# The last layer of a two-layer decoder written out batch by batch, with its weights prepared in the first stage

## The chip, the cores and the metric

One core of a Trainium2 chip runs the whole program. The metric is the device time of one execution in microseconds (us), and lower is better. A core has five engines that run their own instruction streams and meet only at semaphores: TensorE (PE: matmuls and transposes), VectorE (DVE), ScalarE (ACT), GpSimd (POOL) and SyncE (SP), which here issues every DMA. Engines compute on SBUF, an on-chip memory of 128 partitions; TensorE writes to PSUM, a second on-chip memory that VectorE and ScalarE read.

## What is computed

The input is 16 batches of 256 tokens with 256 channels. Two layers follow, each of an attention, a cross attention and a feed-forward part, and behind each of the six a residual and a layer norm. The change touches only the last of the six, and a stretch of the first in which some of its work is put:

```python
def _L1_ffn_ref(x, w1, b1, w2, b2, gamma, beta):
    def act_quant(x):
        scale = 127.0 / jnp.clip(jnp.max(jnp.abs(x), axis=-1, keepdims=True), EPS, None)
        return (jnp.clip(jnp.round(x * scale), -128.0, 127.0), scale)
    def weight_quant(w):
        scale = 1.0 / jnp.clip(jnp.mean(jnp.abs(w)), EPS, None)
        return (jnp.clip(jnp.round(w * scale), -1.0, 1.0), scale)
    def qlinear(x, w, b):
        xq, sx = act_quant(x); wq, sw = weight_quant(w)
        return jnp.einsum('bsd,hd->bsh', xq, wq) / (sx * sw) + b
    h = layernorm(x, gamma, beta)
    h = qlinear(h, w1, b1)                    # 256 -> 1024
    h = jax.nn.gelu(h, approximate=False)
    return qlinear(h, w2, b2)                 # 1024 -> 256
x = _layernorm(x + _L1_ffn_ref(x, ...))
```

Every token needs two maxima (over its 256 normed channels, and over its 1024 values behind the gelu) before its values can be rounded for the two products. The weights become -1, 0 or 1, by one mean for each matrix.

## The kernel before

The tokens stay in SBUF all through, in `x_all`: two tiles of 128 tokens by 256 channels for each batch (NT = 2, B = 16). Five stages run one behind the other, each a block that begins and ends with all engines meeting: `phase_attention` (from 0 to about 283 us), the cross attention, `fake_quant_ffn`, the self attention with the second cross attention, and `ternary_ffn`, the last layer, from about 1704 us on. At the end of a stage GpSimd clears that stage's semaphores.

`ternary_ffn` has two blocks. The first is a prologue: SP loads the two weight matrices (1 MB each) and then seven broadcast rows (`b1`, and `b2`, `gamma`, `beta` once for each tile), VectorE sums the sizes of the weights (L1697), GpSimd adds the sums over the partitions with a `partition_all_reduce` (L1714), and VectorE scales and clips the weights to -1, 0, 1 in two passes for each matrix (L1707, L1709).

The second block goes through the batches in steps. In step n VectorE has, in this order: the bias of the first product of batch n, out of PSUM (`y`, L1732); the first norm of batch n+1 (`normed`, L1749); the last norm of batch n-2, back to `x_all` (`finish`, L1737); the maximum, step, scale and undo factor for the gelu of batch n (`scales`: L1752, L1754, L1756, L1757); the same four for `h` of batch n+1, and its rounding (`x_round`, L1775); the residual of batch n-1 (`z`, L1781) with its statistics (L1784, L1787); the statistics of x of batch n+2 (L1741, L1744). ScalarE has the gelu (L1800), four copies of the transposed gelu out of PSUM (`g_t`, 512 columns each, L1807), one of the transposed x (`x_t`, L1810) and the rounding of the gelu (`g_round`, L1814). TensorE turns the rounded gelu of batch n-1 (L1828), runs its second product (`down_bank`, L1834), turns x of batch n+1 (L1840) and runs its first product (`hid_bank`, L1848). GpSimd multiplies by gamma and adds beta (`h`, L1865, L1867), adds `b2` to x (`x_b2`, L1871), and makes the inverse square roots of both norms (`rstd`: L1856 adds eps, L1858 raises to the power -1/2). Most tiles have one buffer. The steps from 3 on run in a hardware loop (`Fori`) of two steps a turn, and addresses and semaphore values follow the loop's register; the steps before and behind it are written out. SP stores each batch when its `finished` semaphore says so.

In `phase_attention` steps n = -3 to 18 are written out. `w_raw` holds the weights of the first feed-forward part, which VectorE scales and rounds in steps 0 to 5 and TensorE turns in steps 1 to 9 (`turn_weight`); from then on nobody uses it. The change works in steps 10 to 17 of this stage.

## Time and profile before

| what | us |
|---|---|
| median of three timed executions | 1946.09 |
| lowest and highest of them | 1935.46, 1955.7 |
| the profiled execution: its own time | 1947.35 |
| its span, from the first to the last instruction | 1945.6 |
| last layer, from its first instruction (1704.1) to the end of the span | 241.5 |

The page gives each engine's busy time, and its busy share in 40 slices of 48.6 us as a digit (9 is 90% or more). Over the span TensorE is busy for 84%, VectorE for 63%, ScalarE for 53%, GpSimd for 24%; the last five slices are the last layer. "Idle before, releaser" is time in which the engine of a row waited, and what ended the wait. PEclk is the clock that TensorE was granted, as a share of 2.4 GHz.

### The profile page before, as it was taken

The numbers are of one execution on the slowest core, as the hardware profiler recorded it, in microseconds if no ns is written. First come the engines' busy times: TensorE is split into PE (matmuls) and PEld (weight loads), VectorE is DVE, ScalarE is ACT, GpSimd is POOL, SyncE is SP. The second block draws the span as 40 slices with busy tenths as digits, with TensorE's granted clock in tenths as the row PEclk, the third lists the DMA queues.
The fourth block names the chain that finished last, engine by engine and source line by source line (L and its number), as shares of the span: only waits on it lengthen the run. The fifth ranks groups of instructions, "written<-read, shape, count | busy, mean of one in ns | idle before, by whom it ended". The sixth has DMA issues, their size and how long they took to land. (4 is left out here: it accounts for less than half of the span.)

```text
span 1945.6 us, 38928 instructions
## 1 busy us (share of the span) xinstructions
PE 1634.5 (84%) x15019; PEld 1091.4 (56%) x15028; DVE 1223.3 (63%) x2269; ACT 1026.5 (53%) x1570; POOL 465.5 (24%) x508
## 2 busy tenths in 40 slices
PE   5999947999984999997959999997999999416665
PEld 4777726566652444445846666665667776204443
DVE  7875415577752439875627567674656665149997
ACT  4878712666660349664214466654356665215665
POOL 2255450034334000000310012122002222414443
PEclk9999975899995999998979899998689998758888
DMA  3232226466521000000024444444345542120000
GB/s 115 90 96 75 79 64 137 103 160 146 144 84 35 0 1 0 1 1 0 1 53 78 81 79 91 80 75 101 79 119 140 134 135 78 59 71 17 22 22 28
DMA packets 235628, 139.64 MB, mean 72 GB/s; under 512 B 113984, under 2 KB 234560, under 8 KB 235456
## 3 DMA queue, kind: packets, MB, share of 16 engines
q1 hardware_dynamic: 235456, 137.26, 28.4%
q8 instruction: 119, 1.95, 0.4%
q14 instruction: 53, 0.43, 0.1%
HBM read 76.92 MB, written 60.29 MB: 71 GB/s over the span
## 5 line engine op out<-in xcount | busy, mean ns | idle before, releaser
L566 ACT ACTIVATE self_probs<-self_bank 128x512 f32<-128x512 f32 x512 | 268.6, 601 | 107.0 <-PE self_bank L474 105.7
L700 DVE TENSOR_REDUCE self_neg_max<-self_bank 128x2 f32<-128x512 f32 x256 | 158.9, 683 | 116.3 <-PE self_bank L482 116.2
L700 DVE TENSOR_REDUCE shared_neg_max<-self_bank 128x2 f32<-128x512 f32 x256 | 160.2, 681 | 103.3 <-PE self_bank L482 103.3
L700 DVE TENSOR_REDUCE cross_neg_max<-cross_bank 128x2 f32<-128x512 f32 x256 | 160.4, 682 | 84.5 <-PE cross_bank L482 84.0
L1343 PE MATMUL ffn_banks<-ffn_x_turned,up_turned 128*128 128x512 f32 x384 | 166.2, 593 | 0.0
L566 ACT ACTIVATE cross_probs<-cross_bank 128x512 f32<-128x512 f32 x256 | 134.0, 600 | 54.7 <-PE cross_bank L474 54.7
L482 PE MATMUL cross_bank<-cross_rows 16*128 16x256 f32 x1024 | 146.8, 453 | 6.3 <-DMA cross_rows<-turned 6.3
L482 PE MATMUL self_bank<-shared_k_rows,shared_rows 16*128 16x256 f32 x1024 | 141.5, 438 | 9.7 <-DMA shared_rows<-shared_rows_turned 9.1
L474 PE MATMUL cross_bank<-cross_rows 17*128 17x256 f32 x1024 | 137.7, 417 | 10.7 <-ACT cross_probs L566 4.7
L474 PE MATMUL self_bank<-self_rows 17*128 17x256 f32 x1024 | 132.3, 399 | 7.1 <-DMA shared_w_k<-in_L_xattn_w_kv_dram 3.5
L482 PE MATMUL self_bank<-self_rows 16*128 16x256 f32 x1024 | 134.3, 406 | 4.4 <-DMA self_rows<-self_rows_turned 4.4
L474 PE MATMUL self_bank<-shared_rows,shared_k_rows 17*128 17x256 f32 x1024 | 134.5, 411 | 4.1 <-ACT self_probs L566 2.2
L1343 PEld LDWEIGHTS ffn_banks<-ffn_x_turned,up_turned 128*128 128x128 f32 x384 | 72.5, 190 | 89.7 <-issue 87.2
L474 PEld LDWEIGHTS cross_bank<-cross_rows 17*128 17x128 f32 x1024 | 94.4, 196 | 49.7 <-issue 33.8
L1513 DVE TENSOR_REDUCE ffn_peaks<-ffn_gate 128x2 f32<-128x1024 f32 x72 | 87.3, 1213 | 55.2 <-ACT ffn_gate L1402 55.2
L474 PEld LDWEIGHTS self_bank<-self_rows 17*128 17x128 f32 x1024 | 88.8, 186 | 42.4 <-issue 33.5
L474 PEld LDWEIGHTS self_bank<-shared_rows,shared_k_rows 17*128 17x128 f32 x1024 | 92.8, 193 | 34.8 <-issue 22.3
L482 PEld LDWEIGHTS cross_bank<-cross_rows 16*128 16x128 f32 x1024 | 97.9, 213 | 9.7 <-DMA cross_rows<-turned 6.7
L1041 ACT ACTIVATE phase_probs<-phase_banks 128x768 f32<-128x768 f32 x128 | 93.2, 810 | 16.5 <-PE phase_banks L959 16.3
L482 PEld LDWEIGHTS self_bank<-shared_k_rows,shared_rows 16*128 16x128 f32 x1024 | 94.1, 206 | 13.3 <-DMA shared_rows<-shared_rows_turned 9.5
L482 PEld LDWEIGHTS self_bank<-self_rows 16*128 16x128 f32 x1024 | 86.3, 188 | 7.3 <-DMA self_rows<-self_rows_turned 4.6
L1142 DVE TENSOR_SCALAR phase_theta<-phase_banks,phase_rates 128x256 f32<-128x256 f32 x128 | 59.3, 535 | 47.2 <-PE phase_banks L992 47.2
(236 smaller groups left out, 3443.0 us busy)
## 6 DMA issues: line engine op xcount, KB each, us to landing
phase_heads<-phase_heads_t SPq DMA_DIRECT2D x16, 512.0 KB, 2.8
turned<-cross_xc_t SPq DMA_DIRECT2D x16, 512.0 KB, 5.6
cross_rows<-turned SPq DMA_DIRECT2D x64, 128.0 KB, 3.9
cross_heads<-cross_heads_t SPq DMA_DIRECT2D x16, 512.0 KB, 4.7
self_rows_turned<-self_qk_t SPq DMA_DIRECT2D x16, 512.0 KB, 3.0
self_rows<-self_rows_turned SPq DMA_DIRECT2D x64, 128.0 KB, 4.1
shared_heads<-self_heads_t SPq DMA_DIRECT2D x16, 512.0 KB, 3.0
x_all<-in__x_dram SPq DMA_DIRECT2D x16, 256.0 KB, 3.7
```

Of the source, the lines that this page charges most:

```text
L474: mm = nc.tensor.matmul(bank("scores", n * H + h)[:, cols], keys[:, part], q_rows[r:r + ROWS_IN, n % 4, quad, :], start=True, stop=True)
L482: mm = nc.tensor.matmul(bank("plain", u * H + i)[:, cols], q_rows[r:r + DH, u % 4, quad, part], k_rows[r:r + DH, u % 4, 0 if shared else q ...
L566: nc.scalar.activation(probs[:, half, h % 8, :], bank("scores", n * H + h)[:, :], ACT.Exp, scale=exp_scale).then_inc(exp_done, 1)
L700: nc.vector.tensor_reduce(neg_max[:, u % 2, plain_head(i), :], bank("plain", u * H + i)[:, :].rearrange("p (t s) -> p t s", t=NT), AXX, AL ...
L1041: nc.scalar.activation(probs[:, half, at:at + 2, :], banks[:, at:at + 2, 0:W], ACT.Exp, scale=(2.0 * DH) ** -0.5).then_inc(exp_done, 1)
L1142: last = nc.vector.tensor_scalar(theta[:, which, quad, :], banks[:, BANK[name], i * S:i * S + S], rates[:, at:at + 1], rates[:, 2 * QUADS ...
L1343: mm = nc.tensor.matmul(pair_of(job)[:, i % 2, :], w[:, dt, m * P:m * P + P], x_turned[:, dt, c * CHUNK:c * CHUNK + CHUNK], start=(dt == 0 ...
L1513: nc.vector.tensor_reduce(peaks[:, k - 1, 2 * q:2 * q + 2], from_, AXX, ALU.max, apply_absolute_value=True).then_inc(done, 1)
```

## The change

1. **The weights in stage 1.** In steps 10 and 11 SP loads both matrices into the space of `w_raw`. VectorE sums their sizes in steps 12 and 13, TensorE adds the sums over the partitions by a product with a matrix of ones in step 14, VectorE makes mean and reciprocal in step 15 (`take_mean`) and rounds each matrix in three passes in steps 16 and 17 (`ternary`). SP writes them as bf16 to DRAM; the means stay in SBUF. The last layer loads 512 KB for each matrix. Its prologue block, with the `partition_all_reduce`, is gone; four rows are loaded instead of seven, and GpSimd and VectorE repeat them over the tiles by their addresses.
2. **Unrolled and deeper.** The steps n = -4 to 18 are all written out, and most tiles have two, three or four buffers. The last layer is one block.
3. **One set of scales for two maxima.** `look(n)` takes the maximum of `h` of batch n+2 and of the gelu of batch n into one tile of four columns, and makes one step and one reciprocal of them. The undo factors go to GpSimd (`undo_scales`).
4. **Norms.** The first norm goes from VectorE to ScalarE as x times rstd plus a shift that GpSimd makes. The rounding of `h` goes from VectorE to ScalarE (`round_x`). The last norm goes from VectorE to GpSimd (`finish`).
5. **PSUM.** `g_bank` is copied in two pieces of 1024 columns instead of four of 512.

```diff
@@ phase_attention, SP
+                if n in (10, 11):
+                    name = ("w1", "w2")[n - 10]
+                    w = last_weights[name]
+                    sp.wait_ge(w_turned, 9)
+                    sp.dma_start(w_last[:, n - 10, :].rearrange("p (k f) -> p k f", f=w.shape[1]), w.rearrange("(k p) f -> p k f", p=P)).then_inc(last_in, 16)
...
+            for i, name in enumerate(("w1", "w2")):
+                sp.wait_ge(w_ternary, 5 + 3 * i)
+                sp.dma_start(last_ready[name], w_three[:, i, :]).then_inc(w_saved, 16)
+            sp.wait_ge(w_saved, 16 * 2)
@@ phase_attention, TensorE
-                        wait(pe, w_moved, min(n - 1, 9))
+                        wait(pe, w_moved, 10 if n > 14 else min(n - 1, 9))
...
+                if n == 14:
+                    pe.wait_ge(w_summed, 2)
+                    pe.wait_ge(set_up, 6)
+                    nc.tensor.matmul(banks[:, 7, 0:2], ones[:, :], w_sums[:, :], start=True, stop=True).then_inc(w_totalled, 1)
@@ phase_attention, VectorE
+                if n in (12, 13):
+                    sum_sizes(n - 12)
+                if n == 15:
+                    take_mean()
+                if n in (16, 17):
+                    ternary(n - 16)
@@ ternary_ffn, ScalarE
+            for n in range(FIRST, LAST + 1):
+                if in_range(n):
+                    gelu(n)
+                if in_range(n - 1):
+                    move_g(n - 1, 0)
+                if in_range(n + 1):
+                    move_x(n + 1)
+                if in_range(n + 3):
+                    norm(n + 3)
+                if in_range(n - 1):
+                    move_g(n - 1, 1)
+                if in_range(n):
+                    round_g(n)
+                if in_range(n + 2):
+                    round_x(n + 2)
@@ ternary_ffn, GpSimd
+                nc.gpsimd.tensor_tensor(undo[:, n % 4, cols], step_size[:, n % 2, cols], w_mean[:, cols], ALU.mult).then_inc(undone, 1)
...
+                for t in range(NT):
+                    nc.gpsimd.tensor_scalar(shift[:, u % 2, t:t + 1], moments1[:, u % 3, t, 0:1], rstd1[:, u % 2, t:t + 1], -1.0, ALU.mult, ALU.mult).then_inc(rstd1_done, 1)
...
+                for t in range(NT):
+                    nc.gpsimd.tensor_scalar(x_tile(u, t), z[:, u % 3, t, :], moments2[:, u % 3, t, 0:1], rstd2[:, u % 2, t:t + 1], ALU.subtract, ALU.mult).then_inc(finished, 1)
...
+            for n in range(FIRST, LAST + 1):
+                if has_scales(n - 1):
+                    undo_scales(n - 1)
+                if in_range(n + 3):
+                    spread(n + 3)
+                if in_range(n - 1):
+                    add_bias(n - 1)
+                if in_range(n - 3):
+                    finish(n - 3)
+                if in_range(n - 2):
+                    spread2(n - 2)
+                if in_range(n + 3):
+                    affine(n + 3)
@@ ternary_ffn, VectorE, look(n)
+                if in_range(n + 2):
+                    dve.wait_ge(h_done, 2 * (n + 3))
+                    last = nc.vector.tensor_reduce(peak[:, n % 2, 0:NT], h[:, (n + 2) % 3, :, :], AXX, ALU.max, apply_absolute_value=True)
+                if in_range(n):
+                    dve.wait_ge(gelu_done, (n + 1) * NT)
+                    last = nc.vector.tensor_reduce(peak[:, n % 2, NT:2 * NT], g[:, n % 2, :, :], AXX, ALU.max, apply_absolute_value=True)
+                last.then_inc(peaked, 1)
+                dve.wait_ge(peaked, n + 3)
+                nc.vector.tensor_scalar(step_size[:, n % 2, cols], peak[:, n % 2, cols], EPS, 1.0 / QUANT, ALU.max, ALU.mult).then_inc(sized, 1)
+                dve.wait_ge(sized, n + 3)
+                nc.vector.reciprocal(scale[:, n % 2, cols], step_size[:, n % 2, cols]).then_inc(scaled, 1)
```

VectorE's rows for one full step of the last layer before the change, from the bias to the rounding of `h` (the residual and four rows of statistics follow):

```order
L1732 SCALAR_TENSOR_TENSOR ternary_y<-ternary_hid_bank,ternary_x_undo,ternary_b 128x1024 x2
L1749 TENSOR_SCALAR ternary_normed<-x_all,ternary_moments,ternary_rstd 128x256 x2
L1737 TENSOR_SCALAR x_all<-ternary_z,ternary_moments,ternary_rstd 128x256 x2
L1752 TENSOR_REDUCE ternary_g_peak<-ternary_g 128x2
L1754 TENSOR_SCALAR ternary_g_step<-ternary_g_peak 128x2
L1756 RECIPROCAL ternary_g_scale<-ternary_g_step 128x2
L1757 TENSOR_SCALAR ternary_g_undo<-ternary_g_step,ternary_w_mean 128x2
L1752 TENSOR_REDUCE ternary_x_peak<-ternary_h 128x2
L1754 TENSOR_SCALAR ternary_x_step<-ternary_x_peak 128x2
L1756 RECIPROCAL ternary_x_scale<-ternary_x_step 128x2
L1757 TENSOR_SCALAR ternary_x_undo<-ternary_x_step,ternary_w_mean 128x2
L1775 TENSOR_SCALAR ternary_x_round<-ternary_h,ternary_x_scale 128x256 x2
```

And a whole step of VectorE now (lines are those of the changed kernel):

```order
L1922 SCALAR_TENSOR_TENSOR ternary_y<-ternary_hid_bank,ternary_undo,ternary_b 128x1024 x2
L1930 SCALAR_TENSOR_TENSOR ternary_z<-ternary_down_bank,ternary_undo,ternary_x_b 128x256 x2
L1934 BN_STATS ternary_stats<-ternary_z 128x6 x2
L1937 BN_AGGR ternary_moments<-ternary_stats 128x2 x2
L1957 TENSOR_REDUCE ternary_peak<-ternary_h 128x2
L1960 TENSOR_REDUCE ternary_peak<-ternary_g 128x2
L1963 TENSOR_SCALAR ternary_step_size<-ternary_peak 128x4
L1965 RECIPROCAL ternary_scale<-ternary_step_size 128x4
L1943 BN_STATS ternary_stats<-x_all 128x6 x2
L1946 BN_AGGR ternary_moments<-ternary_stats 128x2 x2
```

The rounding of `h`, both norms, two undo factors, one step and one reciprocal have left VectorE; the residual stands ahead of the maxima.

GpSimd's rows for one full step before:

```order
L1865 TENSOR_TENSOR ternary_h<-ternary_normed,ternary_gamma 128x512
L1867 TENSOR_TENSOR ternary_h<-ternary_h,ternary_beta 128x512
L1871 TENSOR_TENSOR ternary_x_b<-x_all,ternary_b 128x512
L1856 TENSOR_TENSOR ternary_var<-ternary_moments,eps 128x2
L1858 TENSOR_TENSOR ternary_rstd<-ternary_var,minus_half 128x2
L1856 TENSOR_TENSOR ternary_var<-ternary_moments,eps 128x2
L1858 TENSOR_TENSOR ternary_rstd<-ternary_var,minus_half 128x2
```

And GpSimd's step now:

```order
L1854 TENSOR_TENSOR ternary_undo<-ternary_step_size,ternary_mean 128x4
L1857 TENSOR_TENSOR ternary_var<-ternary_moments,eps 128x2
L1859 TENSOR_TENSOR ternary_rstd<-ternary_var,minus_half 128x2
L1868 TENSOR_SCALAR ternary_shift<-ternary_moments,ternary_rstd 128x1 x2
L1874 TENSOR_TENSOR ternary_x_b<-x_all,ternary_b 128x512
L1880 TENSOR_SCALAR x_all<-ternary_z,ternary_moments,ternary_rstd 128x256 x2
L1857 TENSOR_TENSOR ternary_var<-ternary_moments,eps 128x2
L1859 TENSOR_TENSOR ternary_rstd<-ternary_var,minus_half 128x2
L1893 TENSOR_TENSOR ternary_h<-ternary_normed,ternary_gamma 128x512
L1895 TENSOR_TENSOR ternary_h<-ternary_h,ternary_beta 128x512
```

Seven instructions have become twelve: the undo factor, two shifts and two tiles of the last norm are new. ScalarE's new step is in the diff: its new instructions are `norm` and `round_x`, two of 256 columns each.

## Rows read from the trace of the kernel before

**Rows 1.** The page: the span, and VectorE's busy tenths in 40 slices

```profile
span 1945.6 us, 38928 instructions
DVE  7875415577752439875627567674656665149997
```

**Rows 2.** Windows: us, busy (xcount) of PE, PEld, DVE, ACT, POOL, PEclk, DMA, GB/s

```profile
1700.00:1721.00 21.00, 0.00 (x0) 0.00 (x0) 10.06 (x11) 0.00 (x0) 0.41 (x1) 0.50 0.55 163
1815.00:1840.00 25.00, 15.32 (x88) 10.32 (x88) 23.74 (x53) 15.24 (x19) 11.20 (x14) 0.86 0.06 21
```

**Rows 3.** Timeline, start of the last layer: start, us, engine, line, [idle before <-releaser]

```profile
1704.13 0.06 DVE L1692 MEMSET ternary_total<- 128x2 f32 x1 [10.61 <-PEq L47]
...
1714.74 0.41 POOL L1714 PARTITION_ALL_REDUCE ternary_total<-ternary_sums  x1 [17.62 <-DVE ternary_sums L1697]
...
1728.42 0.19 POOL L1856 TENSOR_TENSOR ternary_var<-ternary_moments,eps 128x2 f32<-128x2 f32 x1 [13.27 <-issue]
...
1734.83 1.11 PE L1840 MATMUL ternary_x_bank<-ident,ternary_x_round 128*128 128x128 f32 x4 [43.23 <-DVE ternary_x_round L1775]
...
1735.74 0.19 POOL L1856 TENSOR_TENSOR ternary_var<-ternary_moments,eps 128x2 f32<-128x2 f32 x1 [2.86 <-DVE ternary_moments L1744]
...
1736.01 0.71 POOL L1858 TENSOR_TENSOR ternary_rstd<-ternary_var,minus_half 128x2 f32<-128x2 f32 x1
...
1738.65 1.28 DVE L1732 SCALAR_TENSOR_TENSOR ternary_y<-ternary_hid_bank,ternary_x_undo,ternary_b 128x1024 f32<-128x1024 f32 x1 [3.00 <-PE ternary_hid_bank L1848]
```

**Rows 4.** Timeline, end of the last layer: first bias of batch 15, last norm

```profile
1923.60 2.48 DVE L1732 SCALAR_TENSOR_TENSOR ternary_y<-ternary_hid_bank,ternary_x_undo,ternary_b 128x1024 f32<-128x1024 f32 x2 [0.91 <-PE ternary_hid_bank L1848]
...
1939.88 0.74 DVE L1737 TENSOR_SCALAR x_all<-ternary_z,ternary_moments,ternary_rstd 128x256 f32<-128x256 f32 x2 [1.09 <-POOL ternary_rstd L1858]
```

**Rows 5.** Lines of the last layer: forms xcount | busy us, mean ns | idle before

```profile
L1807 ACT ACTIVATE ternary_g_t<-ternary_g_bank,ternary_magic 128x512 bf16<-128x512 f32 x64 | 41.1, 680 | 8.0 <-PE ternary_g_bank L1828 8.0
...
L1814 ACT ACTIVATE ternary_g_round<-ternary_g,ternary_magic,ternary_g_scale 128x1024 f32<-128x1024 f32 x32 | 37.8, 1229 | 0.2 <-DVE ternary_g_undo L1757 0.2
L1752 DVE TENSOR_REDUCE ternary_g_peak<-ternary_g 128x2 f32<-128x2048 f32 x16 | 36.4, 2276 | 1.4 <-ACT ternary_g L1800 1.4
L1800 ACT ACTIVATE ternary_g<-ternary_y 128x1024 f32<-128x1024 f32 x32 | 33.8, 1057 | 14.7 <-DVE ternary_y L1732 13.3
L1737 DVE TENSOR_SCALAR x_all<-ternary_z,ternary_moments,ternary_rstd 128x256 f32 (+1 forms) x32 | 25.0, 823 | 2.2 <-POOL ternary_rstd L1858 2.2
...
L1749 DVE TENSOR_SCALAR ternary_normed<-x_all,ternary_moments,ternary_rstd 128x256 f32 (+1 forms) x32 | 11.6, 406 | 7.3 <-POOL ternary_rstd L1858 7.3
L1775 DVE TENSOR_SCALAR ternary_x_round<-ternary_h,ternary_x_scale 128x256 f32<-128x256 f32 x32 | 9.8, 351 | 0.6
...
L1856 POOL TENSOR_TENSOR ternary_var<-ternary_moments,eps 128x2 f32<-128x2 f32 x32 | 6.2, 194 | 87.7 <-DVE ternary_moments L1787 67.3 <-issue 13.3 <-DVE ternary_moments L1744 6.2
```

**Rows 6.** Timeline of VectorE and GpSimd side by side, then the tile g_step (ns min/median/max)

```profile
1806.07 2.27 DVE L1752 TENSOR_REDUCE ternary_g_peak<-ternary_g 128x2 f32<-128x2048 f32 x1
1806.08 1.27 POOL L1867 TENSOR_TENSOR ternary_h<-ternary_h,ternary_beta 128x512 f32<-128x512 f32 x1
...
1923.71 1.28 POOL L1871 TENSOR_TENSOR ternary_x_b<-x_all,ternary_b 128x512 f32<-128x512 f32 x1
...
L1754 DVE TENSOR_SCALAR ternary_g_step<-ternary_g_peak x16: 169/226/1155, 1745.1 to 1929.5; 128x2 f32<-128x2 f32 x16
```

**Rows 7.** Lines: the same last norm on GpSimd, in the stage before the last layer

```profile
L662 POOL TENSOR_SCALAR x_all<-self_z,shared_mean_var,shared_rstd 128x256 f32<-128x256 f32 x32 | 38.8, 1221 | 1.7
```

**Rows 8.** Timeline of VectorE in stage 1, steps 12, 13 and 17

```profile
210.19 3.71 DVE L1142 TENSOR_SCALAR phase_theta<-phase_banks,phase_rates 128x256 f32<-128x256 f32 x8 [4.81 <-PE phase_banks L992]
...
227.46 0.69 DVE L1184 TENSOR_TENSOR phase_z<-phase_banks,x_all 128x512 f32<-128x512 f32 x1 [7.81 <-PE phase_banks L977]
...
269.37 0.69 DVE L1184 TENSOR_TENSOR phase_z<-phase_banks,x_all 128x512 f32<-128x512 f32 x1 [4.76 <-PE phase_banks L977]
```

**Rows 9.** DMA issues: KB each, median us from issue to landing

```profile
ternary_b<-in_L_ffn_b_dram SPq DMA_DIRECT2D x1, 512.0 KB, 8.5
```

More of the change, by code:

```diff
@@ L1613, in _, with ternary_ffn @@
             norm(CHUNKS - 1)
[L1616 removed]
+def ternary_ffn(nc, x_all, consts, weights, ready_weights, y_dram):
     ident = consts["ident"]
+    w_mean = ready_weights["mean"]
     HID = weights["w1"].shape[1]
```

452 lines of the change are left out of this document (232 added, 220 removed).

## The prediction, made before the changed kernel ran

> **What bounds the kernel now.** Five stages run one behind the other, so I first ask which stages the change reaches. The page's 40 slices show the last layer as VectorE's last five digits, 4, 9, 9, 9, 7: this is the one stretch of the program in which VectorE is full for long [rows 1]. The windows say it in numbers. Between 1815 and 1840 us VectorE is busy for 23.74 of 25 us, ScalarE for 15.24, TensorE for 15.32 at a mean granted clock of 0.86, GpSimd for 11.20, and DMA is nearly idle [rows 2]. So VectorE sets the pace there. The pace: the bias of batch 0 starts at 1738.65 and that of batch 15 at 1923.60 [rows 3, 4]. Fifteen batches in 184.95 us are 12.33 us each.
>
> The timeline of the start shows the rest. The last layer's first instruction is at 1704.13, the first bias 34.5 us later [rows 3]. VectorE works only 10.06 us of the first 21, on sums and roundings of weights, and no other compute engine does anything but one all-reduce [rows 2]. Behind it GpSimd stands for 13.27 us with nothing the profile names as releaser ("issue"), about half of it behind the block's start; its first `var` comes at 1728.42 and everything waits for it [rows 3].
>
> The end: from the bias of batch 15 to the end of the last norm (1939.88 + 0.74 = 1940.62) there are 17.0 us, and 5.0 us more to the end of the span, in which the last store lands [rows 1, 4]. In sum 1704.1 + 34.5 + 15 x 12.33 + 17.0 + 5.0 = 1945.6, the span.
>
> **The new pace, engine by engine.** A share of 25 us in the window, times 12.33, is an engine's work for one batch: VectorE 11.7, ScalarE 7.5, TensorE 7.6, GpSimd 5.5 [rows 2].
>
> VectorE loses the last norm (25.0/16 = 1.56), the first norm (11.6/16 = 0.73), the rounding of `h` (9.8/16 = 0.61), all [rows 5], and two undo factors, one step and one reciprocal, taken as 0.2 each after the least `g_step` [rows 6]: 3.7 us. That leaves 8.0. Since neighbouring durations overlap a little, the saving in start-to-start time is somewhat smaller, about 3.3, which gives 8.4. I take 8.4.
>
> One thing is added. `g_step`, a VectorE tensor_scalar of two columns, takes 169 ns at best but 1155 at worst [rows 6], and `x_all` takes 823 ns in the mean where `normed`, an instruction of the same kind and size, takes 406 [rows 5]. Such an instruction waits for what GpSimd is doing. GpSimd will be nearly always in the middle of an instruction of some 1.2 us, so the one tensor_scalar left in a step waits half of that, 0.6. VectorE: 9.0 us.
>
> ScalarE gains four instructions of 256 columns. The trace has 1229 ns for 1024 columns and 680 for 512 [rows 5]; the same step down again gives 0.41, in all 1.6. The copies of `g_bank` become two of 1024 (2 x 1.2) instead of four of 512 (2.6): 0.2 saved. ScalarE: 7.5 + 1.6 - 0.2 = 8.9 us.
>
> GpSimd gains the last norm, 2 x 1.22 [rows 7], one undo factor and two shifts. No row shows a GpSimd tensor_scalar of one column; the nearest are `var` with 0.19 for two columns [rows 5] and the norm with 1.22 for 256 [rows 7]. I take 0.2, since it is as small as `var`; the upper end would add 2.0. That makes 5.5 + 2.4 + 0.6 = 8.5 of busy time in twelve instructions, between which it needs about 0.07 us each, as between `var` and `rstd` (1735.74 + 0.19 to 1736.01) [rows 3]: 9.3 us.
>
> TensorE has the same work, 7.6 us, and may gain clock, since its pauses shorten. It stays covered, unless it runs at 1.2 GHz throughout.
>
> So three engines stand close together: GpSimd 9.3, VectorE 9.0, ScalarE 8.9. **Do the waits between them allow this?** The tightest ring within a step: gelu of batch n (2 x 1.06), maximum of it (2.28), step and reciprocal (1.0 with the wait for GpSimd), while ScalarE copies `g_bank`, `x_t` and `g_bank` and makes `norm` (1.2 + 0.7 + 0.8 + 1.2 = 3.9) [rows 5]. The scale is there 5.4 us after the gelu's start and ScalarE asks for it after 6.0: no wait. The second copy of `g_bank` needs TensorE's eight transposes, 1.1 us if they run at twice the speed of the four that took 1.11 at the start [rows 3]; these lie beside `x_t` and `norm`. With 2 us for the first product behind them it is ready some 6.7 us after the gelu's start, just when VectorE has done its statistics. GpSimd's affine needs ScalarE's `norm` of the same step, at 4.9 us, and then has 9.3 us of its own until it asks again. Everything fits, with less than 1 us to spare in each place. VectorE lost 5% of the window to such places before, with one engine full; three nearly full engines will lose at least as much. 9.3 x 1.05 gives **9.8 us** for each batch; 9.3 and 10.4 are the ends of this case.
>
> At one place a rule speaks against the change. The windows show no general blocking between VectorE and GpSimd: the 2.27 us maximum ran beside a 1.27 us multiplication or addition of GpSimd and both took their usual time, and so did the 2.48 us bias pair beside GpSimd's 1.28 us [rows 4, 6]. Only instructions like `g_step` and `x_all` were stretched. The Trainium skill (Perfetto Trace Analysis, Optimizing Scalar/DVE Operations) warns that moving work between VectorE and GpSimd "might not help", because they share a port that one of them holds for a whole instruction. By that warning taken for every instruction the two engines' times would add up; by the trace only the tensor_scalar pays. Its page SBUF — State Buffer (Who interferes with whom) draws the line where the rows do: reductions, and instructions with one input in SBUF and outside the two-port modes, do not contend.
>
> **The start.** The first instruction stays at 1704.1, since the stages ahead of it end as before. VectorE's statistics of batch 0 need no weights, 1.05 us; GpSimd's `var`, `rstd` and shifts 1.5 [rows 3]; ScalarE's norm 0.8: 1707.5. The affine then waits for the four rows. Of the old loads, the 512 KB row `b1` landed 8.5 us after its issue behind 2 MB of weights [rows 9]; now 1.4 MB are ahead of the last row, so I take about 6 us, 1710. Affine 2 x 1.27 [rows 6]: 1712.6. ScalarE has the norm of batch 1 ahead of the rounding of batch 0, and that norm needs GpSimd's next 1.5 us: the rounding is done at 1715.7. From the start of the transposes to the first bias it took 3.8 us (1734.83 to 1738.65) [rows 3]: bias of batch 0 at 1719.4. I take GpSimd's wait of 13.27 us as belonging to the all-reduce or to the second block, both gone. If it comes back at the block's start, that is 2 to 6 us.
>
> **The end.** The last norm moves to GpSimd, 2 x 1.22 instead of 0.74 (+1.7). `g_bank` in pieces of 1024 puts one more copy (0.5) and one more group of transposes (1.1) on the last batch's path, and the rounded gelu queues behind whole copies on ScalarE (+1.2): 17.0 becomes 21.5.
>
> **Stage 1.** In steps 12 and 13 VectorE stood idle for 4.81 and 7.81 us waiting for TensorE [rows 8]; a sum of sizes takes 2.3 us, the old prologue's 10.06 us of work having two of them [rows 2]. The three passes in step 17 (about 3.8) go into the 4.76 us before the residual of that step [rows 8]. What would be late if the cover were gone: `indices` of batch 15, hence ScalarE's sine and exponentials, at 2.3 us. SP's wait for `w_turned` holds the storing of batch 9's heads, which are needed a whole step of about 14 us later. The product with ones and `take_mean` sit between steps 14 and 15 of TensorE's scores: 0 to 1 us. Clearing more semaphores is small. I take +0.5 (0 to 5).
>
> **Sum.** 1704.1 + 15.3 + 15 x 9.8 + 21.5 + 5.0 = 1892.9, plus 0.5 for stage 1: 1893.4 against the span of 1945.6. The profiled execution took 1.75 us more than its span and 1.3 us more than the median, so a median of **1894 us**, 2.7% less. Of the 52 us, 38 come from the pace, 19 from the start, and 4.5 go back at the end.
>
> **Rivals.** *The three engines hold each other up (A2).* Each waits for the others in turn, in-order queues and little slack as above; speaking for it, `g_step`'s 1155 ns, and that shifts or the undo could cost GpSimd up to 1.2 us each. Pace 10.4 to 11.8, say 11.0: 1894 + 15 x 1.2 = 1912.
> *The pace doesn't change (B).* Buffers are deeper, but `g_bank`, `hid_bank` and `down_bank` in PSUM still have one each. If the way from the gelu over copy, transposes, second copy and products were the bound, freeing VectorE would bring nothing, and only the start counts: 1894 + 15 x 2.5 = 1932. Against it: VectorE has 95% of the window, ScalarE waits for it and not the reverse.
> *GpSimd becomes the bound at a price that turns the sign (C).* It decides from a pace of 1894 + 15 (P - 9.8) = 1946, P = 13.3. GpSimd would need 4 us more than I give it. If all its instructions excluded all of VectorE's, the two add up to 8.4 + 9.3 = 17.7 and the time to 2012. The undisturbed pairs [rows 4, 6] speak against it.
> *Better than my bound (D).* GpSimd's gaps are smaller and the statistics run ahead: 9.0, 1882.
>
> **How the numbers follow.** Forecast (9.3 to 10.4, 1886 to 1903) 0.62; A2 0.20; B 0.10; C 0.04; D 0.04. About 1% (19.5 us) is what a measurement of this kernel can tell from no change. Faster by more holds the forecast, A2, D and a fifth of B: 0.88. Within 1%: most of B and a little of C, 0.09. Slower: 0.03. The range 1880 to 1927 takes in D, A2 with its upper end, and a first part of B.
>
> **What would show it.** The windows of the middle of the last layer should have GpSimd busy for over 85%, VectorE and ScalarE for about 90%, at a spacing of the first bias of 9.8 us. The first bias comes about 15 us after the stage's first instruction, at a first `var` of GpSimd within 2 us; a long "issue" wait there would show that the all-reduce wasn't its cause. `step_size` should take 0.2 to 1.3 us. Stage 1 should end within 1 us of where it did. Wrong I would be if a shift costs as much as a norm, if one engine waits for another in every step by over 1 us, or if the bias of batch 0 waits for rows or weights.

## The result, and the profile after

The changed kernel takes **1888.23 us** (median of four executions, 1880.57 to 1894.58) against 1948.84 us for the kernel before on the same chip: ratio **0.970 [0.967, 0.973]**. The forecast was 1894 us, its range 1880 to 1927. The profiled execution took 1880.57 us, 1878.8 of them its span.

| in the profiled execution, us | before | predicted | after |
|---|---|---|---|
| last layer's first instruction | 1704.1 | 1704.6 | 1697.9 |
| from there to the bias of batch 0 | 34.5 | 15.3 | 18.0 |
| pace, from bias to bias | 12.33 | 9.8 | 9.19 |
| from the bias of batch 15 to the end of the last norm | 17.0 | 21.5 | 20.1 |
| from there to the end of the span | 5.0 | 5.0 | 4.9 |
| last layer in all | 241.5 | 188.8 | 180.9 |

The last layer is 60.6 us shorter: 15 x (12.33 - 9.19) = 47 from the pace, 16.5 from the start, and 3 lost at the end.

The page's row of VectorE, to be read beside [rows 1], and the windows of the middle, beside [rows 2] (us, busy time and instructions of PE, PEld, DVE, ACT, POOL, then PEclk, DMA share, GB/s):

```profile
span 1878.8 us, 38579 instructions
DVE  7866633667772345976562767678365667614995
```

```profile
1750.00:1850.00 100.00, 76.93 (x474) 53.99 (x473) 87.87 (x162) 93.59 (x115) 88.26 (x120) 0.85 0.09 30
```

VectorE was full for 95% of a window of before, with ScalarE at 61% and GpSimd at 45%. Now three engines stand at 88 to 94% and TensorE at 77%. Per batch (the share times 9.19) that is ScalarE 8.6, VectorE 8.1, GpSimd 8.1, TensorE 7.1 us.

The timeline of the start, to be read beside [rows 3] (start, length, engine, line, [idle before <- releaser]):

```profile
1697.98 0.75 DVE L1943 BATCH_NORM_STATS2 ternary_stats<-x_all 128x6 f32<-128x256 f32 x2 [10.59 <-PEq L47]
...
1699.03 0.20 POOL L1857 TENSOR_TENSOR ternary_var<-ternary_moments,eps 128x2 f32<-128x2 f32 x1 [0.96 <-DVE ternary_moments L1946]
...
1700.12 0.50 POOL L1868 TENSOR_SCALAR ternary_shift<-ternary_moments,ternary_rstd 128x1 f32<-128x1 f32 x2
...
1705.60 1.26 POOL L1893 TENSOR_TENSOR ternary_h<-ternary_normed,ternary_gamma 128x512 f32<-128x512 f32 x1 [4.98 <-DMA ternary_b<-in_L_ffn_b_dram]
...
1715.92 1.28 DVE L1922 SCALAR_TENSOR_TENSOR ternary_y<-ternary_hid_bank,ternary_undo,ternary_b 128x1024 f32<-128x1024 f32 x1 [0.33 <-PE ternary_hid_bank L1768]
```

The statistics of the kernel before, which [rows 3] leaves out, and the bias of batch 15 of the changed kernel, with which its pace is reckoned ((1853.75 - 1715.92) / 15 = 9.19):

```profile
1721.20 0.75 DVE L1741 BATCH_NORM_STATS2 ternary_stats<-x_all 128x6 f32<-128x256 f32 x2 [0.32 <-PEq L1680]
```

```profile
1853.75 2.48 DVE L1922 SCALAR_TENSOR_TENSOR ternary_y<-ternary_hid_bank,ternary_undo,ternary_b 128x1024 f32<-128x1024 f32 x2
```

GpSimd's `var` now comes 1.05 us after the first statistics, where it came 7.2 us after them (1728.42 - 1721.20); its wait of 13.27 us in [rows 3] is gone. A new wait of 4.98 us stands ahead of the first affine: it reads `gamma`, but waits until the last of four rows has landed, and that is a bias row.

The groups of the last layer's middle (forms xcount | busy us, mean ns | idle before), to be read beside [rows 5, 6, 7]:

```profile
L1960 DVE TENSOR_REDUCE ternary_peak<-ternary_g 128x2 f32<-128x2048 f32 x15 | 34.2, 2279 | 2.9 <-ACT ternary_g L1799 2.8
...
L1804 ACT ACTIVATE ternary_g_t<-ternary_g_bank,ternary_magic 128x1024 bf16<-128x1024 f32 x28 | 30.9, 1105 | 4.2 <-PE ternary_g_bank L1747 4.1
...
L1880 POOL TENSOR_SCALAR x_all<-ternary_z,ternary_moments,ternary_rstd 128x256 f32<-128x256 f32 x24 | 29.2, 1227 | 0.0
...
L1827 ACT ACTIVATE ternary_x_round<-ternary_h,ternary_magic,ternary_scale 128x256 f32<-128x256 f32 x30 | 16.2, 588 | 0.0
...
L1815 ACT ACTIVATE ternary_normed<-x_all,ternary_shift,ternary_rstd 128x256 f32<-128x256 f32 x28 | 15.2, 594 | 1.5 <-POOL ternary_shift L1868 1.5
...
L1868 POOL TENSOR_SCALAR ternary_shift<-ternary_moments,ternary_rstd 128x1 f32<-128x1 f32 x28 | 7.0, 264 | 1.4
...
L1963 DVE TENSOR_SCALAR ternary_step_size<-ternary_peak 128x4 f32<-128x4 f32 (+1 forms) x15 | 5.9, 396 | 0.5
```

Instructions that stayed take what they took. ScalarE's of 256 columns take 594 and 588 ns; two of them in a row end 1.08 us after the first's start, so 0.54 each. The small `step_size` takes 396 ns in the mean; its tile's view has 169, 171 and 987 as least, median and greatest, so most of them wait for nothing.

The waits of the same stretch (engine, line <- releaser: us in total, times, longest):

```profile
PE ternary_g_bank L1747 <- ACT ternary_g_t L1804: 24.6, 14, 2.3
POOL ternary_h L1893 <- ACT ternary_normed L1815: 11.6, 12, 3.9
...
DVE ternary_y L1922 <- PE ternary_hid_bank L1768: 7.5, 11, 2.2
...
ACT ternary_g_round L1821 <- DVE ternary_scale L1965: 5.7, 8, 1.6
```

The longest of these is TensorE's for ScalarE's copy of `g_bank`, 1.8 us in 14 steps; GpSimd waits 1.0 us for ScalarE's norm in 12, and VectorE 0.7 for the first product in 11. No engine is full, and none waits for one partner alone.

### The profile page after: what moved, and what is told of

Same layout as the page of the kernel before. It is cut to its first block and busy times, and to the rows that moved or that the text cites. A ratio compares the mean times of both kernels' runs of the same rounds, so it can differ in the third digit from the quotient of the medians.

```text
span 1878.8 us, 38579 instructions
## 1 busy us (share of the span) xinstructions
PE 1612.5 (86%) x15030; PEld 1078.8 (57%) x15030; DVE 1174.0 (62%) x2113; ACT 1047.7 (56%) x1602; POOL 517.3 (28%) x592
## 5 line engine op out<-in xcount | busy, mean ns | idle before, releaser
L482 PE MATMUL self_bank<-shared_k_rows,shared_rows 16*128 16x256 f32 x1024 | 137.6, 427 | 7.5 <-DMA shared_rows<-shared_rows_turned 6.9
L474 PE MATMUL self_bank<-shared_rows,shared_k_rows 17*128 17x256 f32 x1024 | 130.7, 401 | 5.0 <-DVE shared_neg_max L700 2.6
```

The source lines that it names most:

```text
L474: mm = nc.tensor.matmul(bank("scores", n * H + h)[:, cols], keys[:, part], q_rows[r:r + ROWS_IN, n % 4, quad, :], start=True, stop=True)
L482: mm = nc.tensor.matmul(bank("plain", u * H + i)[:, cols], q_rows[r:r + DH, u % 4, quad, part], k_rows[r:r + DH, u % 4, 0 if shared else q ...
```

## The experiments

The stages ahead of the last layer have the same code in all kernels built from the changed one, but for one that leaves the weights' work out of stage 1 (its last layer began at 1712.1 us), and still the last layer of the others began anywhere between 1692.9 and 1711.6 us in their traces. This spread is as large as most effects below. So I compare the last layer by its own length and by its three terms (start, pace, tail, defined as in the table) and give the ratio to the kernel before where there were several executions. Terms of one trace are single measurements. Four kernels with the same middle (the changed one and experiments 3, 10 and 11) gave paces of 9.19, 9.22, 9.19 and 9.25, which tells how well the pace of the changed kernel repeats; the schedule of the kernel before repeats less well, as experiment 2 shows.

**1. Unrolling alone, on the kernel before.**

```diff
+        def over_batches(eng, step, first, last, lead, lag):
+            for n in range(first, last + 1):
+                step(n, n % 2)
```

> The kernel before with one edit: the steps of the last layer are all written out instead of running in a hardware loop. Theory (the fullest engine's work sets the pace): VectorE's work stays 11.7 us for each batch, so the pace of the last layer goes from 12.33 to 11.8-12.2 us and the time falls by 2 to 8 us, ratio 0.996-0.999. Rival (the loop itself, its branches and addresses from registers, made much of the pace): 11.0 us or less, the time falls by over 20 us, ratio under 0.990.

Measured: ratio 1.002 [1.000, 1.005], no gain. In the trace the pace is 13.33, a full microsecond worse than the loop's, and the layer 257.3 us, 16 longer; the stages ahead of it happened to be 12 us shorter in that execution. Over ten executions the whole is only some 4 us longer, so this one trace may overstate the layer's loss. My expectation of a small gain was wrong. Two groups between 1800 and 1900 us show what it waits for:

```profile
L1852 PE MATMUL ternary_hid_bank<-ternary_w,ternary_x_t 128*128 128x512 bf16 x57 | 26.4, 631 | 7.7 <-ACT ternary_x_t L1814 7.0 <-issue 0.7
...
L1736 DVE SCALAR_TENSOR_TENSOR ternary_y<-ternary_hid_bank,ternary_x_undo,ternary_b 128x1024 f32<-128x1024 f32 x15 | 19.3, 1283 | 13.9 <-PE ternary_hid_bank L1852 13.9
```

The timeline of TensorE over a part of a batch, of before and then of the unrolled kernel:

```profile
1843.53 3.17 PE L1834 MATMUL ternary_down_bank<-ternary_w,ternary_g_t 128*128 128x256 bf16 x16
1847.58 0.66 PE L1840 MATMUL ternary_x_bank<-ident,ternary_x_round 128*128 128x128 f32 x4 [0.89 <-DVE ternary_x_round L1775]
1849.24 1.67 PE L1848 MATMUL ternary_hid_bank<-ternary_w,ternary_x_t 128*128 128x512 bf16 x7 [1.00 <-ACT ternary_x_t L1810]
```

```profile
1837.22 1.99 PE L1838 MATMUL ternary_down_bank<-ternary_w,ternary_g_t 128*128 128x256 bf16 x16
1841.21 1.12 PE L1844 MATMUL ternary_x_bank<-ident,ternary_x_round 128*128 128x128 f32 x4 [2.00 <-DVE ternary_x_round L1779]
1843.11 2.74 PE L1852 MATMUL ternary_hid_bank<-ternary_w,ternary_x_t 128*128 128x512 bf16 x6 [0.78 <-ACT ternary_x_t L1814]
```

And the windows, the awaited stretch of before, then one batch and the awaited stretch of the unrolled kernel:

```profile
1848.00:1853.00 5.00, 2.78 (x18) 1.64 (x16) 4.43 (x11) 3.83 (x4) 1.78 (x4) 1.00 0.00 0
```

```profile
1831.38:1845.04 13.66, 9.35 (x45) 5.79 (x44) 11.70 (x27) 7.48 (x10) 5.62 (x7) 0.75 0.06 20
1841.20:1848.20 7.00, 5.99 (x19) 3.49 (x20) 5.21 (x13) 4.14 (x5) 1.75 (x4) 0.51 0.00 0
```

In both kernels the granted clock is 0.50 (1.2 GHz) for a few us at a time and 1.00 (2.4 GHz) in between. Before, the second product falls into the slow part (3.17 us instead of 1.99), and VectorE has other work meanwhile. In the unrolled kernel the slow part is longer, 0.76 in the mean over the fifteen batches instead of 0.82, and the transposes of x (1.12 instead of 0.66) and the first product fall into it, on the way from `x_round` to the bias. VectorE waits for this product 28 times, 29.1 us in all over the layer, against 9.9 us before, and a batch takes longer. This reading is of one trace: what moved the slow part there, and how much of the longer batch is due to it, wasn't tried.

**2. Only the all-reduce replaced, on the kernel before**, by a product with ones on TensorE.

```diff
...
-                    nc.gpsimd.partition_all_reduce(total[:, :], sums[:, :], P, RADD).then_inc(reduced, 1)
+                    nc.tensor.matmul(hid_bank[:, 0, 0:2], ones[:, :], sums[:, :], start=True, stop=True).then_inc(reduced, 1)
...
```

> The kernel before with one edit: the all-reduce of the weight sums on GpSimd is replaced by a product with a matrix of ones on TensorE; the hardware loop and all else stay. Theory (the all-reduce left GpSimd unable to start for some us): GpSimd's first var of the last layer comes within 2 us of the statistics (before: 6.2 us behind them), the last layer is 5-6 us shorter (236 instead of 241.5). Rival (the block's start or the fetch of the loop's code held GpSimd): var still comes over 5 us behind the statistics.

Measured, from the timeline:

```profile
1711.64 0.75 DVE L1741 BATCH_NORM_STATS2 ternary_stats<-x_all 128x6 f32<-128x256 f32 x2 [0.32 <-PEq L1680]
...
1712.69 0.19 POOL L1856 TENSOR_TENSOR ternary_var<-ternary_moments,eps 128x2 f32<-128x2 f32 x1 [24.93 <-DVE ternary_moments L1744]
```

`var` comes 1.05 us after the statistics, against 7.2 in the kernel before, and the first bias after 28.2 us against 34.7. The second block is still there, so it isn't the cause of the wait: the all-reduce is. The pace was 12.70 in this trace, so the two paces of before's schedule that I have differ by 0.4. That took back most of the gain at the start: the layer is 240.3 us in this trace, not the 236 that I expected.

**3. The prologue back into the last layer, on the changed kernel.** All of the change but the weights' work in stage 1.

```diff
...
+                    pool.wait_ge(summed, 3)
+                    nc.gpsimd.partition_all_reduce(total[:, :], sums[:, :], P, RADD).then_inc(reduced, 1)
...
-                if n in (12, 13):
-                    sum_sizes(n - 12)
...
```

> The changed kernel with part 1 undone: stage 1 as before, and the weights rounded in a prologue block of the last layer, with the all-reduce. Theory: pace stays at 9.2 us, the first bias comes 33-35 us behind the stage's first instruction instead of 18.0, the last layer takes 196-199 us instead of 180.9, stage 1 ends up to 0.5 us earlier; ratio to before about 0.977-0.980. Rival (work in stage 1 costs there what it saves at the end): stage 1 gets over 3 us shorter and the whole gains less than 12 us from part 1.

Measured: ratio 0.982 [0.977, 0.988], layer 200.4 us. The start is 37.3 us, 19.4 more than in the changed kernel, the pace 9.22 and the tail 19.6. So the start is one term by itself. It is longer than the 33 to 35 that I expected: from `var` to the first bias it takes 13.3 us, 3.0 more than in the kernel before, where VectorE still made the first norm and the rounding. GpSimd's wait is back with the all-reduce:

```profile
1722.58 0.41 POOL L1719 PARTITION_ALL_REDUCE ternary_total<-ternary_sums  x1 [17.50 <-DVE ternary_sums L1701]
...
1729.07 0.10 POOL L1887 MEMSET ternary_magic<- 128x1 f32 x1 [6.08 <-POOLq L1687]
...
1729.11 0.75 DVE L1933 BATCH_NORM_STATS2 ternary_stats<-x_all 128x6 f32<-128x256 f32 x2 [0.32 <-PEq L1687]
...
1736.17 0.18 POOL L1847 TENSOR_TENSOR ternary_var<-ternary_moments,eps 128x2 f32<-128x2 f32 x1 [6.98 <-issue]
```

GpSimd isn't stopped altogether: two memsets run at 1729.07 and 1729.10, as the block begins. Its first tensor_tensor begins 13.6 us after the start of the all-reduce; in the kernel before it was 13.7, and 14.1 in experiment 1. What GpSimd does in this time the profile doesn't say.

**4. The last norm back on VectorE, on the changed kernel.**

```diff
...
-                    nc.gpsimd.tensor_scalar(x_tile(u, t), z[:, u % 3, t, :], moments2[:, u % 3, t, 0:1], rstd2[:, u % 2, t:t + 1], ALU.subtract, ALU.mult).then_inc(finished, 1)
+                    nc.vector.tensor_scalar(x_tile(u, t), z[:, u % 3, t, :], moments2[:, u % 3, t, 0:1], rstd2[:, u % 2, t:t + 1], ALU.subtract, ALU.mult).then_inc(finished, 1)
...
```

> The changed kernel with the last norm (finish) back on VectorE, ahead of the residual. Theory (the fullest engine's work sets the pace): VectorE goes from 8.3 us of work for each batch to 9.9, GpSimd from 8.5 to 6.0; pace 9.9-10.5 instead of 9.19, the last layer 192-200 us. Rival (the ring from gelu over copies, transposes and products sets the pace): pace stays at 9.2. Second rival (GpSimd was the bound): pace falls below 9.1.

Measured: ratio 0.973 [0.967, 0.978], pace 9.37, tail 18.2, layer 182.8.

```profile
1750.00:1850.00 100.00, 78.14 (x480) 55.22 (x480) 97.30 (x182) 92.32 (x114) 62.78 (x99) 0.85 0.08 27
```

VectorE fills up to 97% and GpSimd falls to 63%, but the pace rises by 0.18 only, where I had expected 0.7 at least. Two norms cost VectorE 1.2 us there and it had about 1.1 to give. Moving the last norm away is worth almost nothing once the rest is done; the ratio can't be told from the changed kernel's.

**5. The first norm and the rounding of `h` back on VectorE**, without the shifts.

```diff
...
-                    nc.scalar.activation(normed[:, u % 2, t, :], x_tile(u, t), ACT.Identity, bias=shift[:, u % 2, t:t + 1], scale=rstd1[:, u % 2, t:t + 1]).then_inc(normed_done, 1)
+                    nc.vector.tensor_scalar(normed[:, u % 2, t, :], x_tile(u, t), moments1[:, u % 3, t, 0:1], rstd1[:, u % 2, t:t + 1], ALU.subtract, ALU.mult).then_inc(normed_done, 1)
...
```

> The changed kernel with the first norm and the rounding of h back on VectorE (GpSimd makes no shifts). ScalarE falls from 8.9 to 6.7 us for each batch, VectorE rises from 8.3 to 9.7 plus up to 1 us in which its four more tensor_scalar instructions wait for GpSimd. Theory (fullest engine): pace 9.8-10.8. Rival (ring through ScalarE's copies): ScalarE has room, pace 8.6-9.1.

Measured: ratio 0.976 [0.970, 0.981], pace 9.73, just under the 9.8 to 10.8 that I expected, layer 192.2.

```profile
1755.00:1855.00 100.00, 58.41 (x429) 43.36 (x428) 98.72 (x195) 70.72 (x69) 80.81 (x97) 1.00 0.08 27
```

Now VectorE alone is the bound, at 98.7%. TensorE has the granted clock at 1.00 (2.4 GHz) for all of this stretch and needs 58 us of 100 for its work; yet the kernel isn't faster, and the pace is slower by 0.54. The better clock didn't make up for a full VectorE.

**6. Two scales again instead of one for two maxima.**

```diff
...
+                    nc.vector.tensor_scalar(step_size[:, n % 2, 0:NT], peak[:, n % 2, 0:NT], EPS, 1.0 / QUANT, ALU.max, ALU.mult).then_inc(sized_h, 1)
+                    dve.wait_ge(sized_h, n + 3)
+                    nc.vector.reciprocal(scale[:, n % 2, 0:NT], step_size[:, n % 2, 0:NT]).then_inc(scaled_h, 1)
...
```

> The changed kernel with a step and a reciprocal of its own for each of the two maxima (four small VectorE instructions in a step instead of two). VectorE 8.3 to 8.7-9.0 us, still under ScalarE's 8.9. Theory: pace 9.2-9.4, last layer within 3 us of 180.9. Rival (each small instruction waits for GpSimd half an instruction and this lies on the way to ScalarE's rounding): pace 9.6 or more, last layer over 187.

Measured (one execution): pace 9.39, layer 185.0, which is 4.1 above the changed kernel's and not within 3; 0.9 of it stands in the start. Joining the scales is worth 0.2 us a batch.

**7 to 9. Idle work added to one engine at a time**, an instruction into a spare tile that nobody waits for.

```diff
...
+                    nc.scalar.activation(spare[:, :], b1[:, 0:512], ACT.Identity, bias=magic[:, 1:2]).then_inc(spare_done, 1)
...
```

```diff
...
+                    nc.gpsimd.tensor_tensor(spare[:, 0:256], gamma[:, :], beta[:, :], ALU.add).then_inc(spare_done, 1)
...
```

```diff
...
+                    nc.vector.tensor_reduce(spare[:, 0:2], b1[:, 0:512].rearrange("p (a d) -> p a d", a=2), AXX, ALU.max, apply_absolute_value=True).then_inc(spare_done, 1)
...
```

> Work on ScalarE that nobody waits for: in each of the last layer's batches one more copy of 128x512 into a spare tile, about 0.6 us by the changed kernel's rows (a 256-column instruction is 0.54 from start to start, a 1024-column one 1.10). If ScalarE, the busiest engine of the changed kernel's last layer (93.6 of 100 us), sets the pace, it goes from 9.19 to 9.75 +- 0.1 and the run is 8 to 10 us longer. If the ring of handovers between the engines sets it and the engines have room, it stays within 0.15 of 9.19.

> The same for GpSimd: one more 128x256 sum of two tiles per batch, about 0.65 us. GpSimd is busy for 88.3 of 100 us, 8.1 of 9.19 per batch, and the small instructions between leave it little: if each engine has the room that its idle time shows, the pace goes to 9.2 to 9.4. If GpSimd's idle time is the cost of its own short instructions and so no room at all, the pace goes up by the whole 0.65, to 9.8.

> The same for VectorE: one more maximum over 128x512 per batch, about 0.6 to 0.7 us. VectorE is busy for 87.9 of 100 us; with the last normalization on it besides (an earlier run) it went to 97.3 of 100 and the pace only to 9.37. So by its room: 9.2 to 9.4. If VectorE were bound by its place in the ring, 9.8.

Measured (one execution each): with more for ScalarE the pace is 9.38, for GpSimd 9.01, for VectorE 9.37. The windows, in this order:

```profile
1750.00:1850.00 100.00, 73.20 (x450) 52.43 (x456) 89.79 (x169) 98.46 (x127) 87.45 (x123) 0.86 0.08 27
```

```profile
1750.00:1850.00 100.00, 77.01 (x479) 55.12 (x485) 89.04 (x167) 95.13 (x117) 96.68 (x134) 0.87 0.09 30
```

```profile
1750.00:1850.00 100.00, 75.09 (x456) 52.97 (x464) 96.32 (x176) 92.39 (x115) 89.92 (x125) 0.85 0.08 27
```

The idle time of each engine was real room: it took in two thirds or more of what was added. ScalarE missed its expectation of 9.75 and also the 0.15 of the other case, so the busiest engine isn't by itself the bound of the changed kernel, nor is its work free. VectorE came in as expected. With extra work on GpSimd, where I expected 9.2 to 9.4, the pace even fell a little. In that trace `step_size` takes 262 ns in the mean instead of 396, which would be 0.13 of the 0.18; why, and whether the gain repeats, stays open, for it is one trace.

**10. The rows of the affine first.** `gamma` and `beta` get a semaphore of their own.

```diff
...
-                sp.dma_start(out[:, :], weights[name].unsqueeze(0).broadcast_to([P, weights[name].shape[0]])).then_inc(rows_in, 16)
+                sp.dma_start(out[:, :], weights[name].unsqueeze(0).broadcast_to([P, weights[name].shape[0]])).then_inc(affine_in if name in ("gamma", "beta") else rows_in, 16)
...
```

> The changed kernel, where gamma and beta have a semaphore of their own, so that GpSimd's first affine waits for these two rows alone and not for b1 and b2 behind the first weights. Theory: of the 4.98 us for which the first multiplication by gamma waited for a DMA, 3-4 go; the first bias comes 14-15 us behind the stage's first instruction instead of 18.0. Rival (the rows land together whatever the order, or the weights are late next): 17-18 us as before.

Measured (one execution): start 14.7, pace 9.19, tail 20.1, layer 177.6. The shared semaphore cost 3.2 us at the start.

**11. The same, and the last batch's closing norm on VectorE**, which is idle by then.

```diff
...
-                if in_range(n - 3):
+                if in_range(n - 3) and n - 3 < B - 1:
                     finish(n - 3)
...
```

> Two edits that attack the two terms that stood against the sum, the start and the tail: scale and offset rows of the norms get a semaphore of their own, so the first hidden tile waits only for the two rows that it reads (an earlier look gave 3.3 us less at the start), and the last batch's two closing normalizations go from GpSimd (1.22 us each) to VectorE (0.59 each by the run with the last norm there), which is idle by then. Expected: first bias 14.7 us into the stage, pace 9.19, tail 18.8 to 19.2, together 4.3 us less than the changed kernel: 1884 +- 6 as the median, ratio to the kernel before 0.967 to 0.968. If the tail is set by the chain before the normalizations alone, it stays at 20.1.

Measured: start 14.8, pace 9.25, tail 18.0, layer 176.6, 4.3 us less than in the changed kernel, as expected. The start still has a wait for a row:

```profile
1708.94 1.26 POOL L1894 TENSOR_TENSOR ternary_h<-ternary_normed,ternary_gamma 128x512 f32<-128x512 f32 x1 [1.83 <-DMA ternary_beta<-in_L_ffn_beta_dram]
```

As a whole it can't be told from the changed kernel: median 1885.04, ratio 0.970 [0.965, 0.975]. The gain shows in the terms, not in the time, in which the other stages' spread is larger.

**12. One batch fewer under way, on the changed kernel.** Statistics, norm, rstd and affine one step nearer to their use; no instruction is added or removed.

```diff
...
-                if in_range(n + 3):
-                    norm(n + 3)
+                if in_range(n + 2):
+                    norm(n + 2)
...
```

> The changed kernel with the first norm one batch nearer to its use: statistics, norm and affine of batch n+2 instead of n+3 are in step n, so one batch fewer is under way; no instruction is added or taken away. GpSimd has its affine last in its step and VectorE's two maxima begin with that result. If the depth is what lets the three nearly full engines run side by side, GpSimd's step (undo to affine, some 9.0 us by its durations of the changed kernel) and VectorE's way from that affine to the step size (0.69 + 2.28 + 0.36, 3.3 us) now stand one behind the other: pace 12.0 to 12.6, as slow as the kernel before, 45 to 50 us longer than the changed kernel (ratio 0.99 to 1.0). If the work of the busiest engine is what counts and the depth is spare, the pace stays below 9.6 and the ratio at 0.97. Between the two lies a ring that hides part of it, 10 to 11.

Measured: ratio **1.007 [1.004, 1.009]**: the whole gain is gone. Pace 13.52, layer 247.2. The timeline of VectorE, at the step's seam, and the waits between 1760 and 1860 us:

```profile
1804.90 0.30 DVE L1937 BATCH_NORM_AGGREGATE ternary_moments<-ternary_stats 128x2 f32<-128x6 f32 x2
1810.92 0.69 DVE L1957 TENSOR_REDUCE ternary_peak<-ternary_h 128x2 f32<-128x512 f32 x1 [5.72 <-POOL ternary_h L1895]
1811.53 2.28 DVE L1960 TENSOR_REDUCE ternary_peak<-ternary_g 128x2 f32<-128x2048 f32 x1
1813.84 0.17 DVE L1963 TENSOR_SCALAR ternary_step_size<-ternary_peak 128x4 f32<-128x4 f32 x1
```

```profile
DVE ternary_peak L1957 <- POOL ternary_h L1895: 40.0, 7, 5.7
ACT ternary_g_round L1821 <- DVE ternary_scale L1965: 31.2, 7, 4.5
POOL ternary_undo L1854 <- DVE ternary_step_size L1963: 23.1, 7, 3.3
```

VectorE stands 5.7 us in every step for GpSimd's affine, GpSimd 3.3 for the step size behind it, ScalarE 4.5 for the scale. The two engines work one after the other. I had expected 12.0 to 12.6; the rest is GpSimd's own waits within its step, 0.88 for the moments and 0.80 for ScalarE's norm, as its timeline has them. The same work with one step less of distance is as slow as the kernel before, although no engine is over 65% busy between 1760 and 1860 us. Distance and order go together here: the affine is the last thing in GpSimd's step and the maxima that read it stand early in VectorE's. Whether another order within the step would have kept a part of the gain wasn't tried.

## Why the prediction came out, point by point

**What bounds before.** VectorE did. Experiment 5, which gives it 1.3 of the 3.7 us back that the change takes away, is bound by it again. That only VectorE mattered is too simple: over the fifteen batches it was busy for 171 us in the kernel before and for the same 171 to 172 us in experiments 1 and 2, while the pace was 12.33, 13.33 and 12.70. Its work, 11.4 us a batch, is the floor, and waits such as that for the slow product of experiment 1 come on top.

**Pace, 9.8 predicted, 9.19 measured.** The mechanism was right and the size off by 0.6 on the safe side, 9 us in all; 9.19 lies below the 9.3 that I had named as the lower end of this case. By engine: VectorE predicted 9.0, measured 8.1: the small `step_size`, to which I gave a wait of 0.6 for half a GpSimd instruction, waited 0.2 in the mean (396 ns against a median of 171), and the rest is overlap of neighbours. GpSimd predicted 9.3, of them 8.5 of work and 0.8 of gaps, measured 8.1 busy. The gaps needn't be as large either: experiment 8 puts one more instruction into each batch, after which GpSimd is idle for 0.3 us of 9.01, and the pace doesn't rise at all. ScalarE predicted 8.9, measured 8.6, by two errors that cancel in part: a 256-column instruction costs 0.54 and not the 0.41 that I had drawn on from the steps between 1024 and 512 columns (0.5 us a batch too little), while a copy of 1024 columns took 1.105 and not 1.2, and neighbours overlap. Last, the 5% for engines that miss each other: with the busiest engine at 8.6, the trace has 9.19, 7% more. So the allowance was right and the engine's work in front of it too large. The likeliest bound, named as GpSimd, was not the one: none of the three is alone. TensorE, which I thought might gain clock, had 0.86 in the mean over the fifteen batches, against 0.82 before, and was busy for 6.9 us a batch instead of 7.7; it isn't full in either.

**The warning about VectorE and GpSimd.** Maxima and bias beside GpSimd kept their 2279 and 1280 ns, as in [rows 4, 6]. The rule of the Trainium skill (Perfetto Trace Analysis, Optimizing Scalar/DVE Operations) that moving work between the two might not help holds here in a weak form only: undoing the last norm's move costs 0.18 a batch. Not because their times add up, though: VectorE and GpSimd were busy for 176 of 2 x 100 us side by side. The stretching of VectorE's own `x_all` next to GpSimd is real. Here is a pair of them in the kernel before, and what GpSimd begins meanwhile:

```profile
1804.47 1.68 DVE L1737 TENSOR_SCALAR x_all<-ternary_z,ternary_moments,ternary_rstd 128x256 f32 x2
1804.72 1.27 POOL L1865 TENSOR_TENSOR ternary_h<-ternary_normed,ternary_gamma 128x512 f32<-128x512 f32 x1 [2.76 <-DVE ternary_normed L1749]
```

The last pair, with GpSimd idle, takes 0.74 [rows 4]. In that trace the 27 of these instructions that lie beside one of GpSimd's take 0.90 us in the mean, the 5 others 0.40 to 0.42; in experiment 4 it is 12 at 0.90 in the mean and 20 at 0.40 to 0.42.

**Start, 15.3 predicted, 18.0 measured.** That GpSimd's long wait belonged to the all-reduce was taken on an assumption; experiments 2 and 3 show it, from both sides. The miss is the landing of the rows, put at 1710 - 1704.1 = 5.9 us; the affine began 7.7 us after the stage's first instruction. The remaining 0.9 is mostly ScalarE's norm and rounding in a row, 1.08 each instead of 0.8. Experiment 10 takes 3.2 us off the start.

**Tail, 21.5 predicted, 20.1 measured.** The norm on GpSimd costs what was said: taking it back gives 1.9 (experiment 4) or 2.1 (11, against 10), predicted 1.7. The alternation of transposes and copies of the last `g_bank` is there as well, TensorE waiting 1.30 and ScalarE 1.25 us; the price of queueing, 1.2, was too high, since nothing is left to queue behind.

**Stage 1, +0.5 predicted, +0.6 measured** at the next stage's first row of GpSimd (286.82 before, 287.41 after), but that is one trace, and the lowest of ten. In the nine others with the same code of stage 1 this row lies between 288.4 and 293.6, and at 289.0 in experiment 3, which has none of this work there; the kernel before and experiments 1 and 2 have 286.3 to 286.8. So the cost is somewhere between nothing and 7 us and isn't resolved by these traces; my 0 to 5 was the better statement. Most of the passes and sums do lie beside other work. The last layer began 6.2 us earlier all the same: the later stages, whose code is the same, were 6.8 us shorter. I had not foreseen that such stages would vary by 10 us from trace to trace. Against the sum of 1893.4 the span is 14.6 us shorter, 7.9 of it from the last layer and 6.7 from the stages ahead; the median stands 7.7 us above the profiled execution. The forecast is 5.8 us off the median, nearer than its terms are to the trace, and that is partly luck.

**The signs of being wrong.** Of the three that I had named, one came about and one in part. A shift costs 264 ns and not as much as a norm. The bias of batch 0 did wait for rows, 4.98 us. And TensorE waits for ScalarE by 1.8 us in nearly every step; it isn't one of the three engines that I had counted as full, and the pace held.

**The rivals.** A2 (11.0) and B (pace unchanged) fell with 9.19, C too. B did name a real thing, though the wrong place: the pace can stay as it was with less work on VectorE, if the distance between producer and consumer is short (experiment 12). I had given no price to a lack of distance; one step of it, with the buffers left as they are, is 4.3 us a batch, more than all the moved instructions together (3.7 by my list). D (9.0) was closest to the measured pace, at a chance of 0.04 too low.

**What made the time.** Taken one at a time from the changed kernel: one batch of distance 4.3 us a batch, first norm and rounding 0.5, last norm 0.2, scales 0.2, weights in stage 1 about 20 us of the last layer once, less what stage 1 pays for it. Taken alone on the kernel before, unrolling gave nothing. The prices don't add up to the difference of 3.1 and need not: work moved off VectorE is worth something only where the steps are far enough apart. Whether depth alone would have helped the kernel before wasn't tried, nor were the buffers, the copies of 1024 columns or the residual's place ahead of the maxima undone one at a time.

## What to carry to other kernels

Add up each engine's work for one unit, take the largest, and add 5 to 10% if three engines come close to it: this gave the pace to 0.6 us, and here the allowance was 7% over the busiest engine. Then ask for each handover whether producer and consumer lie in the same step; one step of distance was worth more here than any instruction that was moved. Give each group of loads that is read first a semaphore of its own, and compare a stage by its own terms when the rest of the program varies by more than the effect.

## What the hardware showed that I had not expected

- A `partition_all_reduce` that the profile shows with 0.41 us delays GpSimd's first tensor_tensor behind it: `var` came 7.2 and 7.1 us behind the statistics with it (kernel before, experiment 3), 1.05 without it (experiment 2). In experiment 3 two memsets ran in between.
- The granted clock of TensorE swings between 0.50 (1.2 GHz) and 1.00 (2.4 GHz) from batch to batch and within one. In experiment 1 awaited work fell into the low part, and a batch took longer. In experiment 5 it was 1.00 all the way from 1755 to 1855 us.
- VectorE's 128x256 norm took 0.40 to 0.42 us by itself and 0.90 in the mean beside an instruction of GpSimd, while maxima and bias kept their time.
- ScalarE's time for 128 partitions of fp32 was 1.23 us for 1024 columns, 0.59 for 256: four times fewer columns take only half as long.
